# Finishing head pairs in the encoder's buffer, and the end of the kernel in three column chunks

## The diff under test

Every head has its own tiles that VectorE masks: two in even heads, three in odd ones. The copy of the next head's lower row moves from VectorE to ScalarE, behind its exponential of tile 8. A pair is kept, divided and finished in the encoder's buffer itself; the clipping at zero becomes a ReLU of the negated values on ScalarE. VectorE's share of it comes at other tiles. From the last head on the columns go in three chunks: reciprocal, division and ELU of the last pair, and the first three products. TensorE begins with the first three pairs' part of the first product, half of it before the last head's banks are copied. The output goes in five stores.

```diff
-    BY_VECTOR = (3, 7)
-    BY_POOL = [k for k in range(NT) if k not in BY_VECTOR]
+    BY_VECTOR = ((3, 9), (2, 5, 9)) * (HEADS // 2)
+    BY_POOL = [[k for k in range(NT) if k not in mine] for mine in BY_VECTOR]
+
+    def given(h, k, tiles_of):
+
+        return sum(len(tiles_of[i]) for i in range(h)) + sum(1 for i in tiles_of[h] if i <= k)
...
-            for a, z in ((0, full // 2), (full // 2, full)):
+            stores = ((0, 4), (4, 7), (7, 9), (9, full))
+            for a, z in stores:
...
                     if k == 1 and h:
                         keep_head(h - 1)
-                if h >= 2 and b == 0:
-                    elu(h // 2 - 1)
+                    if k == 3 and h >= 3 and b:
+                        elu(h // 2 - 1)
+                    if k == 8 and h < HEADS - 1:
+                        keep_low(h + 1)
...
-                    e.wait_ge(S["enc_ready"], h // 2)
+                    e.wait_ge(S["sums_out"], 48 * (h // 2 - 1) + 32)
                 mine, other = slice(b * HD, (b + 1) * HD), slice((1 - b) * HD, (2 - b) * HD)
                 for c, (a, z) in enumerate(CHUNKS):
                     e.activation(sums[mine, a:z], head_bank(h, c)[other, 0:z - a], ACT.Copy).then_inc(S["head_kept"], 1)
-                    e.activation(heads2[mine, a:z], head_bank(h, c)[mine, 0:z - a], ACT.Copy).then_inc(S["head_kept"], 1)
+                    e.activation(encT[mine, h // 2, a:z], head_bank(h, c)[mine, 0:z - a], ACT.Copy).then_inc(S["head_kept"], 1)
...
             def elu(pair):
+                e.wait_ge(S["ev_b"], pair + 1)
+                if pair:
+                    e.wait_ge(S["enc_ready"], pair)
+                e.activation(neg, encT[:, pair, 0:N], ACT.Relu, scale=-1.0).then_inc(S["ev_c"], 1)
                 e.wait_ge(S["ev_c"], pair + 1)
-                e.activation(neg, neg, ACT.Exp).then_inc(S["ev_exp"], 1)
-
+                e.activation(neg, neg, ACT.Exp, scale=-1.0).then_inc(S["ev_exp"], 1)
+
+            def keep_low(h):
+                e.wait_ge(S[f"ab{h % 2}_in"], 32 * (h // 2 + 1))
+                if h:
+                    e.wait_ge(S["t_ready"], given(h - 1, NT, BY_POOL))
+                    e.wait_ge(S["t_own"], given(h - 1, NT, BY_VECTOR))
+                e.activation(low, AB[h % 2][1], ACT.Copy).then_inc(S["low_ready"], 1)
+
+            keep_low(0)
             for h in range(HEADS):
                 head(h)
+            def relu1(c):
+                a, z = WIDE[c]
+                for m in range(2):
+                    e.wait_ge(S["o1_done"], 2 * c + m + 1)
+                    e.activation(o1T[:, m, a:z], bank(3 * m + c, z - a), ACT.Relu, bias=bcols[:, m:m + 1]).then_inc(S["o1_kept"], 1)
+
+            def relu2(c):
+                a, z = WIDE[c]
+                e.wait_ge(S["o2_done"], c + 1)
+                e.activation(o2T[:, a:z], bank(c, z - a), ACT.Relu, bias=bcols[:, 2:3]).then_inc(S["o2_kept"], 1)
+
+            def relu3(c):
+                a, z = WIDE[c]
+                for m in range(2):
+                    e.wait_ge(S["o3_done"], 2 * c + m + 1)
+                    e.activation(o3T[:, m, a:z], bank(3 * (1 - m) + c, z - a), ACT.Relu, bias=bcols[:, 3 + m:4 + m]).then_inc(S["o3_kept"], 1)
+
+            def elu_last(c):
+                a, z = CHUNKS[c]
+                e.wait_ge(S["ev_b"], HEADS // 2 + c)
+                e.activation(neg[:, a:z], encT[:, DC - 1, a:z], ACT.Relu, scale=-1.0).then_inc(S["ev_c"], 1)
+                e.wait_ge(S["ev_c"], HEADS // 2 + c)
+                e.activation(neg[:, a:z], neg[:, a:z], ACT.Exp, scale=-1.0).then_inc(S["ev_exp"], 1)
+
             keep_head(HEADS - 1)
-            elu(HEADS // 2 - 1)
             e.wait_ge(S["mlp_in"], 96)
-            for m in range(2):
-                e.wait_ge(S["o1_done"], m + 1)
-                e.activation(o1T[:, m, :], ps[:, m * 1536:m * 1536 + NP], ACT.Relu, bias=bcols[:, m:m + 1]).then_inc(S["o1_kept"], 1)
-            e.wait_ge(S["o2_done"], 1)
-            e.activation(o2T, ps[:, 0:NP], ACT.Relu, bias=bcols[:, 2:3]).then_inc(S["o2_kept"], 1)
-            for m in range(2):
-                e.wait_ge(S["o3_done"], m + 1)
-                off = (1 - m) * 1536
-                e.activation(o3T[:, m, :], ps[:, off:off + NP], ACT.Relu, bias=bcols[:, 3 + m:4 + m]).then_inc(S["o3_kept"], 1)
+            elu_last(0)
+            elu_last(1)
+            relu1(0)
+            elu_last(2)
+            relu1(1)
+            relu2(0)
+            relu1(2)
+            relu2(1)
+            relu3(0)
+            relu2(2)
+            relu3(1)
+            relu3(2)
...
-                e.tensor_tensor(out=heads2, in0=heads2, in1=inv, op=ALU.mult).then_inc(S["ev_b"], 1)
-                clip(pair)
-
-            def divide_last(pair):
-                e.wait_ge(S["head_kept"], 12 * (pair + 1))
-                e.reciprocal(sums, sums).then_inc(S["inverses"], 1)
-                e.wait_ge(S["inverses"], pair + 1)
-                e.tensor_tensor(out=heads2, in0=heads2, in1=sums, op=ALU.mult).then_inc(S["ev_b"], 1)
-                clip(pair)
-
-            def clip(pair):
-                e.wait_ge(S["ev_b"], pair + 1)
-                if pair > 0:
-                    e.wait_ge(S["enc_ready"], pair)
-                ts(neg, heads2, 0.0, None, ALU.min).then_inc(S["ev_c"], 1)
+                e.tensor_tensor(out=encT[:, pair, 0:N], in0=encT[:, pair, 0:N], in1=inv, op=ALU.mult).then_inc(S["ev_b"], 1)
+
+            def divide_last(c):
+                a, z = CHUNKS[c]
+                e.wait_ge(S["head_kept"], 6 * (HEADS - 1) + 2 * (c + 1))
+                e.reciprocal(sums[:, a:z], sums[:, a:z]).then_inc(S["inverses"], 1)
+                e.wait_ge(S["inverses"], HEADS // 2 + c)
+                e.tensor_tensor(out=encT[:, DC - 1, a:z], in0=encT[:, DC - 1, a:z], in1=sums[:, a:z], op=ALU.mult).then_inc(S["ev_b"], 1)
+
+            def elu_last(c):
+                a, z = CHUNKS[c]
+                e.wait_ge(S["ev_exp"], HEADS // 2 + c)
+                e.scalar_tensor_tensor(out=encT[:, DC - 1, a:z], in0=neg[:, a:z], scalar=-1.0, in1=encT[:, DC - 1, a:z],
+                                       op0=ALU.add, op1=ALU.max).then_inc(S["enc_ready"], 1)
...
-                e.tensor_copy(low, AB[b][1]).then_inc(S["low_ready"], 1)
...
-            FINISH = {(0, 5): invert, (0, 9): divide, (1, 0): elu}
+            FINISH = {(0, 8): invert, (1, 1): divide, (1, 9): elu}
             for h in range(HEADS):
                 head(h)
-            for finish_pair in (divide_last, elu):
-                finish_pair(HEADS // 2 - 1)
+            divide_last(0)
+            divide_last(1)
+            elu_last(0)
+            divide_last(2)
+            elu_last(1)
+            elu_last(2)
...
+            def hidden1(m, c, ks):
+                a, z = WIDE[c]
+                for k in ks:
+                    last = e.matmul(bank(3 * m + c, z - a), m1[:, k, m * P:(m + 1) * P], encT[:, k, a:z], start=(k == 0), stop=(k == DC - 1))
+                return last
+
+            def end_hidden1(c):
+                e.wait_ge(S["enc_ready"], DC + c)
                 for m in range(2):
-                    for a, z in WIDE:
-                        e.matmul(ps[:, m * 1536 + a:m * 1536 + z], m1[:, c, m * P:(m + 1) * P], encT[:, c, a:z], start=(c == 0), stop=False)
-            e.wait_ge(S["enc_ready"], DC)
-            for m in range(2):
-                for a, z in WIDE:
-                    last = e.matmul(ps[:, m * 1536 + a:m * 1536 + z], m1[:, DC - 1, m * P:(m + 1) * P], encT[:, DC - 1, a:z], start=False, stop=True)
-                last.then_inc(S["o1_done"], 1)
-            e.wait_ge(S["o1_kept"], 2)
-            for a, z in WIDE:
-                for c in range(2):
-                    last = e.matmul(ps[:, a:z], m2[:, c, :], o1T[:, c, a:z], start=(c == 0), stop=(c == 1))
-            last.then_inc(S["o2_done"], 1)
-            e.wait_ge(S["o2_kept"], 1)
-            for m in range(2):
-                off = (1 - m) * 1536
-                for a, z in WIDE:
-                    last = e.matmul(ps[:, off + a:off + z], m3[:, m * P:(m + 1) * P], o2T[:, a:z], start=True, stop=True)
-                last.then_inc(S["o3_done"], 1)
-            e.wait_ge(S["o3_kept"], 2)
-            for t in range(NT):
+                    hidden1(m, c, (DC - 1,)).then_inc(S["o1_done"], 1)
+
+            def hidden2(c):
+                a, z = WIDE[c]
+                e.wait_ge(S["o1_kept"], 2 * (c + 1))
+                for k in range(2):
+                    last = e.matmul(bank(c, z - a), m2[:, k, :], o1T[:, k, a:z], start=(k == 0), stop=(k == 1))
+                last.then_inc(S["o2_done"], 1)
+
+            def hidden3(c):
+                a, z = WIDE[c]
+                e.wait_ge(S["o2_kept"], c + 1)
+                for m in range(2):
+                    e.matmul(bank(3 * (1 - m) + c, z - a), m3[:, m * P:(m + 1) * P], o2T[:, a:z], start=True, stop=True).then_inc(S["o3_done"], 1)
+
+            def result(t):
```

(72 more changed lines are left out.)

## The program it belongs to

```python
Wh = jnp.einsum('nf,hfd->hnd', x, W)
e_src = jnp.einsum('hnd,hd->hn', Wh, a1)
e_dst = jnp.einsum('hnd,hd->hn', Wh, a2)
e = jax.nn.leaky_relu(e_src[:, :, None] + e_dst[:, None, :], ALPHA)
e = jnp.where(adj[None] > 0, e, NEG)
att = jax.nn.softmax(e, axis=-1)
h = jnp.einsum('hnm,hmd->hnd', att, Wh)
h = jax.nn.elu(h)
enc = jnp.transpose(h, (1, 0, 2)).reshape(x.shape[0], -1)
out = jax.nn.relu(enc @ W1.T + b1)
out = jax.nn.relu(out @ W2.T + b2)
out = jax.nn.relu(out @ W3.T + b3)
out = out @ W4.T + b4
```

## The kernel as it stood

| what | value |
|---|---|
| time, median of 3 runs (lowest to highest) | 1757.78 us (1756.28 to 1757.78) |
| profiled execution: its own time / its span | 1758.47 us / 1756.7 us |
| TensorE busy / VectorE busy / ScalarE busy / GpSimd busy | 1393.7 / 1444.5 / 1093.0 / 673.7 us |
| the eight heads, first GpSimd mask addition to last product of the last head | 1439.84 to 1689.09 us |
| from there to the end of the span | 67.6 us |

### Profiler output for the unedited kernel

One profiled execution on the slowest core, in us unless ns is written; L12 is line 12 of the kernel. 1 busy time (PEld: TensorE's weight loads), 2 busy tenths in 40 slices (PEclk: granted clock), 3 DMA queues, 4 the chain that ended last, 5 costly groups with the idle time before them and its releaser, 6 DMA issues.

```text
span 1756.7 us, 13613 instructions
## 1 busy us (share of the span) xinstructions
PE 1393.7 (79%) x3984; PEld 676.0 (38%) x3984; DVE 1444.5 (82%) x2093; ACT 1093.0 (62%) x1723; POOL 673.7 (38%) x491
## 2 busy tenths in 40 slices
PE   6999989878999541978899998698982019898796
PEld 3444445533444220563344443343541004343342
DVE  6655666369999999966999999999869979888843
ACT  3302225369999999826999999986362016575631
POOL 0000002125756556301656655620000029898830
PEclk9999999998999775989999999799986559999999
DMA  7602322100011000000201011203042010211201
GB/s 293 237 0 77 112 107 83 66 0 1 17 66 66 0 1 0 1 0 1 81 33 34 33 50 59 94 33 116 34 167 78 32 66 32 80 49 52 65 0 64
DMA packets 30143, 104.38 MB, mean 59 GB/s; under 512 B 4944, under 2 KB 5840, under 8 KB 29944
## 3 DMA queue, kind: packets, MB, share of 16 engines
q1 hardware_dynamic: 30072, 103.56, 17.1%
HBM read 97.69 MB, written 5.86 MB: 59 GB/s over the span
## 4 chain that ended last, share of the span: by engine, by line
DVE 38%; PE 35%; issue 10%; POOL 8%; ACT 6%; DMA 2%; SPq 0%; ACTq 0%; DVEq 0%; POOLq 0%
PE ps L1359 10%; DVE ps L1069 8%; POOL arena L461 7%; DVE arena L1069 7%; DVE arena L1259 7%; PE ps L1386 4%; PE ps L1433 4%; PE ps L1592 3%; DVE ps L1181 2%; PE ps L1455 2%; PE ps L1494 2%; PE ps L1403 2%; DVE arena L1325 2%; PE ps L1687 1%; DVE arena L1174 1%
## 5 line engine op out<-in xcount | busy, mean ns | idle before, releaser
L1359 PE MATMUL ps<-arena 128*128 128x512 f32 x858 | 377.7, 596 | 10.4 <-ACT arena L645 7.2
L452 POOL TENSOR_SCALAR arena<-arena 128x1 f32<-128x1 f32 x192 | 188.2, 980 | 253.4 <-ACT arena L567 252.0
L567 ACT ACTIVATE arena<-arena 128x1354 bf16<-128x1354 f32 x192 | 273.5, 1424 | 8.3 <-POOL arena L446 2.4
L1069 DVE SCALAR_TENSOR_TENSOR ps<-arena 128x1354 f32<-128x1354 f32 x168 | 273.8, 1630 | 0.6
L1069 DVE SCALAR_TENSOR_TENSOR arena<-arena 128x1354 bf16<-128x1354 f32 x168 | 272.6, 1622 | 0.4
L575 ACT ACTIVATE arena<-arena 128x1354 bf16<-128x1354 f32 x192 | 270.8, 1410 | 0.0
L1687 PE MATMUL ps<-arena 128*128 128x512 f32 x528 | 216.6, 570 | 45.9 <-ACT arena L837 27.9
L453 POOL TENSOR_SCALAR arena<-arena 128x1 f32<-128x1 f32 x192 | 238.4, 1242 | 18.6
L1359 PEld LDWEIGHTS ps<-arena 128*128 128x128 f32 x858 | 163.1, 191 | 213.2 <-issue 200.2
L461 POOL TENSOR_TENSOR arena<-arena 128x1354 f32<-128x1354 f32 x72 | 221.6, 3114 | 27.8 <-DVE arena L1325 27.8
L1455 PE MATMUL ps<-arena 128*128 128x512 f32 (+2 forms) x568 | 190.2, 486 | 16.5 <-ACT arena L653 8.7
(11 more groups left out here) (193 smaller groups left out, 1924.8 us busy)
## 6 DMA issues: line engine op xcount, KB each, us to landing
arena<-adjT_blocks SPq DMA_DIRECT2D x44, 704.0 KB, 4.1
arena<-score_rows SPq DMA_DIRECT2D x24, 677.0 KB, 4.2
arena<-adj_rows SPq DMA_DIRECT2D x22, 704.0 KB, 4.5
arena<-adjT_rows SPq DMA_DIRECT2D x22, 704.0 KB, 5.6
arena<-L_gnn_U SPq DMA_DIRECT2D x4, 1024.0 KB, 9.4
x_spill<-arena SPq DMA_DIRECT2D x1, 2816.0 KB, 9.1
arena<-x_spill SPq DMA_DIRECT2D x1, 2816.0 KB, 10.6
out<-arena SPq DMA_DIRECT2D x2, 1280.0 KB
```

The source lines that it names most:

```text
L452: step(e.tensor_scalar(ge[:, c], signs[:, c], float(N), mid[:, c], ALU.add, ALU.mult))
L567: e.activation(ACT_SCRATCH[0], E[:, t, :], ACT.Sign, bias=mid[:, t:t + 1], accum_out=signs[:, t:t + 1]).then_inc(S["act_sum"], 1)
L1069: e.scalar_tensor_tensor(out=OWN_SCRATCH[passes[0] % 2], in0=E[:, t, :], scalar=mid[:, t:t + 1], in1=E[:, t, :], op0=ALU.is_gt, op1=ALU.mu ...
L1359: last = e.matmul(acc, lhs[:, k, :], rhs[:, k, :], start=(k == 0), stop=(k == NT - 1 and not last_open))
```

## Expected

The heads were taken as bound by turns, after the change by TensorE's 222 us; 14 us off there and about 13 us behind the last head gave 1730 us, with 8 chances in 10 between 1720 and 1742 us.

## Timing with the edit

The edit saved 1.7% of the run time.

The kernel took 1727.36 us (median of 4 runs, 1725.71 to 1731.04) against 1757.78 us before: a ratio of 0.9832 with a 95% interval of 0.9818 to 0.9845, about 30 us. The profiled execution took 1726.97 us, with a span of 1725.1 us against 1756.7 us.

A forecast was written before the change was run, and what follows sets the result against it.

The forecast's parts named there:

- The end: Behind the last head: of 67.6 us before the end, shorter waits and a smaller last store save about 13 us.
- TensorE's wait for the last head's copies: Behind the last head: the 3.5 us before the first product go.
- middle products that no longer wait for ScalarE: Behind the last head: steps of the middle products follow each other without waiting for ScalarE, some 6 us less.
- a smaller last store: At the kernel's end: of 8.4 us behind VectorE's last addition some 4 us stay.
- The heads: Stage of the eight heads: ends near 1675 us instead of 1689 us, 14 us off.
- TensorE, with 222 us of products, then sets the pace: In the eight heads: products at 0.42 us each make 222 us, above VectorE's 214 us and GpSimd's 210 us.
- The four additions taken from GpSimd: In the heads: moving four additions to VectorE takes about 12 us from GpSimd, at about 3 us each on VectorE.
- the forecast of GpSimd's work, 210 us: In the heads: GpSimd's remaining 68 additions at 3.1 us each take 210 us.
- VectorE delays its tiles whenever it finishes a pair: In the heads before the change: GpSimd idles 27.8 us, all behind VectorE; no saving was priced for these waits.
- The way to slower: At head changes: ScalarE's lower-row copy waits for VectorE's last tile and empties the rings, seven times; time near 1773 us.

## Review

### Why the prediction was right, and where it was not

The forecast was 1730 us, with a range of 1720 to 1742 us; measured were 1727.4 us (ratio to the kernel before 0.9832, 95% interval 0.9818 to 0.9845). The main cause of the outcome is twofold, and both halves were put back one at a time. In the eight heads, GpSimd, which sets the pace, no longer waits behind VectorE's finishing of the head pairs (division and ELU): with the old way of finishing them put back alone, the kernel took 1743.1 us, 15.7 us more. Behind the last head, the three column chunks and the early start of the first product let TensorE work without a pause: with whole widths and the late start put back there alone it took 1738.1 us, 10.7 us more. The five stores give another 2.5 us by the trace (8.2 us from VectorE's last addition to the end with three, 5.7 us with five). These add up to 28.9 us of the 30.4 us between the two medians.

- **The end, 13 us forecast, 13.3 us measured.** Right in size, and in reason but for one term. The forecast took off 3.5 us for TensorE's wait for the last head's copies, some 6 us for middle products that no longer wait for ScalarE, and some 4 us for a smaller last store (nearer 14 us in sum). The 3.5 us are gone, and so are the three waits behind them, but these were 1.5 us each, 4.6 us in all. From the last head's last product to the last product of the kernel it is 47.2 us instead of 57.8 us, 10.6 us less, and TensorE is busy in nearly all of it. Of the 2.5 us that the waits leave over, some 1.5 us (an estimate) went because the first 3.4 us of products behind the wait of 3.5 us had run at a granted clock of 0.57, and after the change it is 1.00 throughout. Behind VectorE's last addition 5.7 us of the 8.4 us stayed, where the forecast had 4 us.
- **The heads, 14 us forecast, 17.7 us measured: right in direction, wrong in the reason given.** The step that failed is that TensorE, with 222 us of products, then sets the pace. That sum priced a product at 0.42 us, from 62 products in 26.12 us of the last head before the change. But this stretch began right after TensorE had waited 4.9 us: its granted clock was 0.50 in the first 3 us, and the products there took twice as long (0.85 us from one of 512 columns to the next, later 0.43 us). At a granted clock of 1.00, 42 products take 16.17 us, 0.385 us each, which would be 203 us for eight heads; the page's row for all 528 of them had 216.6 us before the change and has 209.4 us after it. After the change TensorE waits 34.9 us at the heads' products, 17.1 us of it before the first one, and GpSimd works 219.8 of the 226.8 us between its first and last addition: GpSimd is still what binds.
- **The four additions taken from GpSimd, forecast at about 12 us: wrong.** GpSimd's work fell by 1.8 us only. With the old split put back alone (two tiles of every head masked by VectorE), the kernel took 1724.9 us (ratio 0.9820, 0.9804 to 0.9837), no slower. An addition that leaves GpSimd saves it 2.75 us, but on VectorE it holds one of GpSimd's other additions up by about 1.3 us, and VectorE, which has to form all tiles, comes later with the next one: with the old split GpSimd works 5.3 us more and idles 4.7 us less. The same contention made the forecast of GpSimd's work, 210 us, 10 us too low: with the old way of finishing the pairs put back, its 68 additions did take 211.8 us, and the other 8.0 us came with the new way, which left GpSimd nearly no idle time for VectorE's instructions to fall in.
- **What was forecast only in passing was the cause.** The forecast named it at the start, that VectorE delays its tiles whenever it finishes a pair, and later counted the clipping and one wait per pair among what VectorE loses; but it went by busy times, and gave GpSimd's waits no price. Of the 20.6 us that GpSimd idled in the heads, 13.6 us went. The 15.7 us that the old way of finishing cost have two parts, about equal: with VectorE's clipping put back, the new places kept, the heads were 8.2 us longer (1736.6 us for the kernel); the other 7.5 us came when the steps went back to their old places too. The clipping on ScalarE at the old places was not run. Before, VectorE, which works in order, stood 7.8 us in all for the sums on their way through memory and 6.6 us for ScalarE's exponential, in three pairs; after, it waits at none of these steps.
- **The way to slower, ScalarE's copy of the lower row emptying the rings: it did not happen.** GpSimd waits 0.4 us at each change of heads. The copy hardly matters either way: back on VectorE, the kernel took 1728.7 us.

That the total came out within 3 us is partly luck, because two errors met: TensorE's work was taken 13 us too large (222 us for 209.4 us) and GpSimd's 10 us too small, so that the wrong engine set the pace at nearly the right time, and the end of the heads was forecast for 1675 us and came at 1670.8 us.

### What to carry to other kernels

Where one engine feeds a slower one tile by tile, look for the steps in its queue that wait for something else, a way through memory or another engine's result: such a wait costs the fed engine its tiles, since nothing behind the step in its queue starts either. Moving the step some tiles later, until its operand is there, took the waits away here. Before moving work between VectorE and GpSimd, see in the trace how long each one's instruction takes beside the other's; here about half of each addition that left GpSimd (1.3 of 2.75 us) came back as a slower one. Price an engine's work from a stretch that it runs at full granted clock, not from one that begins after a wait.

### What the runs showed of the hardware

**VectorE and GpSimd take turns, an instruction at a time.** These are three rows of GpSimd's timeline in the kernel after, three additions of the same size:

```profile
1514.44 2.75 POOL L466 TENSOR_TENSOR arena<-arena 128x1354 f32<-128x1354 f32 x1
...
1524.36 4.09 POOL L466 TENSOR_TENSOR arena<-arena 128x1354 f32<-128x1354 f32 x1
1528.97 4.02 POOL L466 TENSOR_TENSOR arena<-arena 128x1354 f32<-128x1354 f32 x1 [0.53 <-DVE arena L1366]
```

And VectorE's mask additions beside the first and the last of them:

```profile
1514.79 3.83 DVE L1371 TENSOR_TENSOR arena<-arena 128x1354 f32<-128x1354 f32 x1
...
1528.82 1.56 DVE L1371 TENSOR_TENSOR arena<-arena 128x1354 f32<-128x1354 f32 x1
```

The one at 1514.79 us came after GpSimd's had begun and took 3.83 us, until 1.43 us after GpSimd's end at 1517.19 us; the one at 1528.82 us came first, took 1.56 us, and GpSimd's beside it took 4.02 us. The Trainium skill states the rule in "SBUF — State Buffer", section "Who interferes with whom": a VectorE instruction with two inputs in SBUF contends with a GpSimd instruction that reads SBUF, and the ports that the two share are an exclusive lock. The trace agrees: of each of the two pairs the second took longer than alone, by 2.3 us (VectorE, 3.83 against 1.56 us) and by 1.3 us (GpSimd, 4.02 against 2.75 us). It counts up, too: 68 additions of 2.75 us and 26 such VectorE instructions in the heads (20 mask additions, 3 divisions, 3 last steps) at 1.3 us each make 221 us, and the page's row says 219.8 us; with the old split put back, 72 and 22 of them make 227 us, and the row says 225.1 us. The last step is a scalar_tensor_tensor and slows GpSimd as much (two additions beside it took 6.80 us, where two alone take 5.5 us). The clipping has one input, but it too took 0.87 us where GpSimd was idle (with the old way of finishing put back) and 3.3 us beside it (before the change); the tiles' own instruction, one input in SBUF and one in PSUM, took 1.52 to 1.63 us in all 88 cases.

**The granted clock after a wait.** TensorE's last head in the kernel before, with the wait ahead of it:

```profile
1662.97 26.12 PE L1687 MATMUL ps<-arena 128*128 128x330 f32 x62 [4.89 <-ACT arena L851]
```

Most of the last head in the kernel after:

```profile
1654.59 16.17 PE L1731 MATMUL ps<-arena 128*128 128x512 f32 x42 [0.40 <-ACT arena L842]
```

Windows of the kernel before, the last head and then the first products behind it (busy time of each engine, then the granted clock, PEclk, the DMA share and GB/s):

```profile
1663.00:1666.00 3.00, 3.00 (x5) 1.53 (x6) 3.00 (x2) 2.93 (x5) 3.00 (x2) 0.50 0.01 3
1666.00:1670.00 4.00, 4.00 (x9) 1.90 (x8) 3.60 (x4) 3.14 (x4) 4.00 (x3) 0.72 0.00 0
1670.00:1689.00 19.00, 19.00 (x51) 9.31 (x49) 7.07 (x4) 8.45 (x6) 12.07 (x4) 1.00 0.00 0
...
1692.60:1696.00 3.40, 3.40 (x5) 1.61 (x6) 3.40 (x1) 0.00 (x0) 0.00 (x0) 0.57 0.00 0
```

The clock was at its lower level (1.2 GHz) right after the wait of 4.9 us and rose to 2.4 GHz within the next 7 us. Behind the wait of 3.5 us at the end of the last head it was down again, 0.57 over the next 3.4 us. In the kernel after, TensorE's waits at the changes of heads are at most 2.75 us; the granted clock of the last three pairs is 0.97, 0.97 and 1.00 where it was 0.95 in each, and 1.00 from 1654.6 us to the last product.
